# Cross-attention kernel: transposed Q, K and V projections, operands placed by DMA, a context load in four pieces

### What does this kernel compute?

```python
B, L, C, S = 4, 256, 256, 1601; NH, KVH, HD, GROUPS = 32, 8, 8, 4
q = hidden_state @ Wq + bq
k = encoder_hidden_state @ Wk + bk
v = encoder_hidden_state @ Wv + bv
q = q.reshape(b, l, KVH, GROUPS, HD).transpose(0, 2, 3, 1, 4)
k = k.reshape(b, s, KVH, HD).transpose(0, 2, 1, 3)
v = v.reshape(b, s, KVH, HD).transpose(0, 2, 1, 3)
scores = jnp.einsum('bkgld,bksd->bkgls', q, k) / sqrt(HD)
scores = scores + encoder_attention_mask[:, :, None, :, :]
attn = jax.nn.softmax(scores, axis=-1)
out = jnp.einsum('bkgls,bksd->bkgld', attn, v)
...   # output projection, layer norm, then the mixing block (256 steps per head, gates, feed-forward)
```

### What was edited?

The projections of q, k and v are computed transposed, with the channels on the partitions: the columns of the weights are first put in another order on GpSimd, q's bias enters as a matmul with a row of ones, and that of k and v on ScalarE at the eviction. So the bf16 parts come out with channels on the partitions, and 24 DMA transfers per batch (6 terms, 2 halves, q and k) put them on their rows of q_t and k_t, which now exist twice. The transposes of the stacks, the copies of repeated terms and VectorE's evictions of the preparation are gone; V gets transposes of its own. The preparation has 15 rounds where it had 25, placed every 5 positions of the order where it was 6. The splits are in-place and in pieces; in batch 0 they run on VectorE, otherwise on GpSimd. The context load is four transfers with a semaphore each. Two masks are reduced on VectorE (absolute maximum), two on ScalarE as before. The maximum's matmuls contract 48 rows and the scores' 51, where both had 64. The diff, cut to its core:

```diff
-PREP = ([("ctxT", n, "act") for n in range(CTX_ROUNDS)] + [("xT", 0, "act"), ("q", 0, "dve")]
-        + [("kv", n, "dve") for n in range(KV_ROUNDS)])
-for _u in range(UNITS):
-    PREP += [("qT", _u, "act"), ("kT", 2 * _u, "act"), ("kT", 2 * _u + 1, "dve")]
-PREP_ACT = sum(r[2] == "act" for r in PREP)
-PREP_DVE = len(PREP) - PREP_ACT
-BEFORE_UNITS = len(PREP) - 3 * UNITS
...
+CTX_ROUNDS, KV_ROUNDS, VT_ROUNDS = -(-ST // 2), -(-S // BANK), -(-ST // 8)
+PREP = [("xT", 0), ("ctxT", 0), ("ctxT", 1), ("q", 0), ("ctxT", 2), ("kv", 0), ("ctxT", 3), ("ctxT", 4), ("kv", 1),
+        ("ctxT", 5), ("ctxT", 6), ("kv", 2), ("kv", 3), ("vT", 0), ("vT", 1)]
+PREP_AT = {step: n for n, step in enumerate(PREP)}
+CTX_USED = PREP_AT["ctxT", CTX_ROUNDS - 1] + 1
+PLACED = 2 * 2 * TERMS * 16
...
+        at = split_at = start + LEAD + PREP_START
+        for k in range(2 * TERMS):
+            add(start + UNIT + TURN + 1 + 2 * k, "place", b + 1, 0, ("q", *divmod(k, TERMS)))
+            add(start + 2 * UNIT + TURN + 1 + 2 * k, "place", b + 1, 0, ("k", *divmod(k, TERMS)))
+        for n, (what, i) in enumerate(PREP):
             add(beside_values(at), "prep", b + 1, 0, n)
+            if what in ("q", "kv"):
+                split_at = max(split_at, at + 4)
+                for k in range(5):
+                    add(split_at, "split", b + 1, 0, (what, 5 * i + k))
+                    split_at += 2
...
+    for n in range(PREP_AT["vT", 0]):
+        if PREP[n][0] == "q":
+            first += [("mask_max", 0, batch, 0) for batch in range(2)]
         first.append(("prep", 0, 0, n))
-        if n in (CTX_ROUNDS + 1, BEFORE_UNITS - 1):
-            first += [("split", 0, int(n == BEFORE_UNITS - 1), k) for k in range(5)]
-        if n in (CTX_ROUNDS + 1, CTX_ROUNDS + 3, BEFORE_UNITS, BEFORE_UNITS + 2):
-            batch = (CTX_ROUNDS + 1, CTX_ROUNDS + 3, BEFORE_UNITS, BEFORE_UNITS + 2).index(n)
-            first += [("mask_sum", 0, batch, lt) for lt in range(LT)]
-    first.append(("v_copy", 0, 0, 0))
+        what, i = PREP[n]
+        if what in ("q", "kv"):
+            first += [("split", 0, 0, (what, 5 * i + k)) for k in range(5)]
+        if what == "q":
+            first += [("place", 0, 0, ("q", *divmod(k, TERMS))) for k in range(2 * TERMS)]
+    first += [("mask_sum", 0, batch, lt) for batch in range(2, B) for lt in range(LT)]
+    first += [("place", 0, 0, ("k", *divmod(k, TERMS))) for k in range(2 * TERMS)]
...
+            def place(eng, b, what, half, term):
+
+                rows = slice(SPLIT * half + HD * term, SPLIT * half + HD * (term + 1))
+                if what == "q":
+                    eng.wait_ge(q_split, 5 * (b + 1))
+                else:
+                    eng.wait_ge(k_clear, 1)
+                    eng.wait_ge(k_split, 5 * KV_ROUNDS * (b + 1))
+                if b == 1:
+                    eng.wait_ge(mask_summed, (B - 2) * LT)
+                if b > 1:
+                    eng.wait_ge(sc_full, E_PER_UNIT * UNITS * (b - 1))
+                    eng.wait_ge(max_done, A_PER_UNIT * UNITS * (b - 1))
+                if what == "q":
+                    eng.dma_start(q_t[rows, b % 2, :, :, :], q_part[:, Q_PART[term], half, :]).then_inc(operands_in[b % 2], 16)
+                else:
+                    eng.dma_start(k_t[rows, b % 2, :, 0:S], k_part[32 * half:32 * (half + 1), K_PART[term], :]).then_inc(operands_in[b % 2], 16)
...
-                    sp.dma_start(x_bat[:], x[b, :, :].rearrange("(t p) c -> p t c", p=P)).then_inc(ctx_loaded, 16)
-                    sp.dma_start(ctx_nat[:, 0:ST - 1, :],
-                                 ctx_in[b, 0:(ST - 1) * P, :].rearrange("(t p) c -> p t c", p=P)).then_inc(ctx_loaded, 16)
-                    sp.dma_start(ctx_nat[0:SLAST, ST - 1, :], ctx_in[b, (ST - 1) * P:S, :]).then_inc(ctx_loaded, 16)
+                    sp.dma_start(x_bat[:], x[b, :, :].rearrange("(t p) c -> p t c", p=P)).then_inc(x_loaded, 16)
+                    for n, loaded in enumerate(ctx_loaded):
+                        lo, hi = 4 * n, min(4 * n + 4, ST)
+                        r = rows_of(hi - 1)
+                        sp.dma_start(ctx_nat[0:r, lo:hi, :],
+                                     ctx_in[b, lo * P:(hi - 1) * P + r, :].rearrange("(t p) c -> p t c", p=r)).then_inc(loaded, 16)
...
+                for kind, b, _, n in FIRST:
+                    if kind == "place":
+                        place(sp, b, *n)
+                sp.wait_ge(prep_done, CTX_USED)
...
+                pool.wait_ge(weights_in, 48)
+
+                for half in range(2):
+                    for j in range(CT):
+                        pool.tensor_copy(wq_p[:, j, half * P:(half + 1) * P].rearrange("p (d u g) -> p d u g", d=HD, u=UNITS),
+                                         wq[:, j, :].rearrange("p (u half g d) -> p half d u g", u=UNITS, half=2, d=HD)[:, half]).then_inc(wq_ready, 1)
+                    pool.tensor_copy(wkv[:, :, 32 * half:32 * (half + 1)].rearrange("p j (d u) -> p j d u", d=HD),
+                                     wk[:].rearrange("p j (u half d) -> p half j d u", half=2, d=HD)[:, half]).then_inc(wq_ready, 1)
...
-                def split(batch, which, step):
-
-                    full, rest, aug, parts, done = (
-                        (q_f[:], q_rest, q_aug[:], Q_PART, q_split),
-                        (k_f[:].rearrange("p t n -> p (t n)"), k_rest, k_aug[:], K_PART, k_split))[which]
-
-                    def left(k):
-                        value = full if k == 0 else rest[:]
-                        return value.rearrange("p (h d) -> p h d", d=HD)
-
+                def split(batch, what, step):
+
+                    i, step = divmod(step, 5)
                     k = step // 2
-                    part = block_of(aug, parts.index(k))
+                    if what == "q":
+                        full, part, done, at = q_f[:], q_part[:, k], q_split, 5 * batch
+                    else:
+                        lo, hi = BANK * i, min(BANK * (i + 1), S)
+                        full, part, done, at = kv_t[0:SPLIT, lo:hi], k_part[:, k, lo:hi], k_split, 5 * (KV_ROUNDS * batch + i)
                     if step:
-                        pool.wait_ge(done, 5 * batch + step)
+                        pool.wait_ge(done, at + step)
                     else:
-                        pool.wait_ge(prep_dve, PREP_DVE * batch + (1 + KV_ROUNDS if which else 1))
+                        pool.wait_ge(prep_done, len(PREP) * batch + PREP_AT[what, i] + 1)
+                        pool.wait_ge(operands_in[(batch - 1) % 2], PLACED * ((batch + 1) // 2))
                     if step % 2 == 0:
-                        pool.tensor_copy(part, left(k)).then_inc(done, 1)
+                        pool.tensor_copy(part, full).then_inc(done, 1)
                     else:
-                        pool.tensor_tensor(left(k + 1), left(k), part, ALU.subtract).then_inc(done, 1)
-
-                pool.wait_ge(operands_clear, 4)
-                for kind, batch, u, n in FIRST + STEADY:
-                    if kind == "turn":
+                        pool.tensor_tensor(full, full, part, ALU.subtract).then_inc(done, 1)
...
                         elif what == "q":
-                            pe.wait_ge(prep_act, PREP_ACT * batch + CTX_ROUNDS + 1)
-                            for lt in range(LT):
+                            after("xT", 0)
+                            for jo in range(CT):
                                 for j in range(CT):
-                                    mm = pe.matmul(out[:, lt * C:(lt + 1) * C], x_t[:, j, lt * P:(lt + 1) * P], wq[:, j, :],
-                                                   start=(j == 0), stop=(j == CT - 1))
+                                    mm = pe.matmul(out[:, jo * L:(jo + 1) * L], wq_p[:, j, jo * P:(jo + 1) * P], x_t[:, j, :],
+                                                   start=(j == 0), stop=False)
+                                mm = pe.matmul(out[:, jo * L:(jo + 1) * L], bq_p[:, jo * P:(jo + 1) * P], ones_row[:], start=False, stop=True)
                         elif what == "kv":
-                            for t in range(4 * i, min(4 * i + 4, ST)):
-                                r = rows_of(t)
-                                for j in range(CT):
-                                    mm = pe.matmul(out[0:r, (t % 4) * P:(t % 4 + 1) * P], ctx_t[:, j, t * P:t * P + r],
-                                                   wkv[:, j, :], start=(j == 0), stop=(j == CT - 1))
-                        elif what == "qT":
-                            if i == 0:
-                                pe.wait_ge(q_split, 5 * (batch + 1))
-                                pe.wait_ge(q_copied, batch + 1)
-                            for hh in range(GROUPS):
-                                for lt in range(LT):
-                                    pair = q_aug[:, lt, UH * i + 2 * hh:UH * i + 2 * hh + 2, :].rearrange("p h c -> p (h c)")
```

(128 more changed lines are left out.)

130 lines of the change are left out of this document (45 added, 85 removed).

### What does the profiler show before the change?

The page is one execution under the profiler, slowest core; times in us unless marked ns, Lnnn a source line. Parts: engine busy times, 40 slices in busy tenths (PEclk is TensorE's granted clock), DMA queues, the critical chain, the costliest instruction groups (busy, mean ns, idle before and its releaser), DMA issues. The chain is left out here.

```text
span 927.0 us, 13699 instructions
## 1 busy us (share of the span) xinstructions
PE 786.1 (85%) x5179; PEld 342.5 (37%) x5179; DVE 709.3 (77%) x1299; ACT 566.8 (61%) x1062; POOL 165.8 (18%) x219
## 2 busy tenths in 40 slices
PE   3388999898999899999989999898858988966878
PEld 3332233322224222223422222222145656755666
DVE  2199878799887889988779999993046769858756
ACT  3712867888886888888698888888831221010132
POOL 2500023000001300001220000005123324543200
PEclk9755999999999999999999999999987989978889
DMA  8802000011100002010000000000000000000001
GB/s 307 262 2 80 13 1 1 2 43 42 72 1 2 1 1 85 7 66 2 2 1 2 2 2 1 1 2 2 1 1 0 1 1 0 1 1 0 1 0 46
DMA packets 18027, 24.50 MB, mean 26 GB/s; under 512 B 2972, under 2 KB 16424, under 8 KB 17960
## 3 DMA queue, kind: packets, MB, share of 16 engines
q1 hardware_dynamic: 17528, 23.40, 7.4%
q10 hardware_dynamic: 432, 0.20, 0.1%
HBM read 22.35 MB, written 1.05 MB: 25 GB/s over the span
## 5 line engine op out<-in xcount | busy, mean ns | idle before, releaser
L847 DVE TENSOR_REDUCE max_part<-p_ring 128x1 f32<-128x512 f32 x768 | 470.3, 682 | 38.0 <-PE p_ring L617 35.5
L759 ACT ACTIVATE probs<-p_sc 128x512 f32<-128x512 f32 (+1 forms) x832 | 434.3, 600 | 92.0 <-PE p_sc L649 91.9
L649 PE MATMUL p_sc<-q_t,k_t 64*128 64x512 bf16 (+1 forms) x832 | 255.2, 385 | 54.2 <-ACT probs L759 50.9
L617 PE MATMUL p_ring<-k_t,q_t 64*128 64x512 bf16 (+1 forms) x1024 | 265.4, 351 | 7.5 <-issue 4.4
L669 PE MATMUL p_pv<-probs,v_aug 128*32 128x512 f32 (+1 forms) x1664 | 223.3, 609 | 0.1
L649 PEld LDWEIGHTS p_sc<-q_t,k_t 64*128 64x128 bf16 (+1 forms) x832 | 64.8, 95 | 330.4 <-ACT probs L759 267.1
L617 PEld LDWEIGHTS p_ring<-k_t,q_t 64*128 64x128 bf16 x1024 | 69.4, 95 | 53.3 <-DVE max_part L847 36.5
L453 POOL TENSOR_TENSOR max_split<-neg_max,zeros 128x16 bf16<-128x16 f32 x16 | 3.6, 223 | 338.8 <-DVE neg_max L857 338.8
L1477 DVE TENSOR_TENSOR_SCAN states<-w_all,states,kv_in 128x256 f32<-128x256 f32 x64 | 48.6, 831 | 0.3
L669 PEld LDWEIGHTS p_pv<-probs,v_aug 128*32 128x32 f32 (+1 forms) x1664 | 32.8, 108 | 41.3 <-issue 31.3
L1119 PE MATMUL bank<-mixed,w_t 128*128 128x256 f32 x128 | 33.9, 412 | 9.1 <-issue 9.1
(11 more groups left out here) (172 smaller groups left out, 790.1 us busy)
## 6 DMA issues: line engine op xcount, KB each, us to landing
mask<-in_mask_Bx1xSxS_ff_dram SPq DMA_DIRECT2D x4, 1601.0 KB, 9.1
ctx_nat<-in_ctx_dram SPq DMA_DIRECT2D x4, 1536.0 KB
probs<-in_mask_Bx1xSxS_ff_dram SPq DMA_DIRECT2D x1, 1601.0 KB, 17.1
w_nat<-in_mask_Bx1xSxS_ff_dram SPq DMA_DIRECT2D x1, 1601.0 KB, 20.5
x_bat<-in_x_dram SPq DMA_DIRECT2D x4, 256.0 KB
x_nat<-in_x_dram SPq DMA_DIRECT2D x1, 1024.0 KB
out_dram<-o_nat SPq DMA_DIRECT2D x4, 256.0 KB, 2.1
q_t<-max_t SPq DMA_DIRECT2D x32, 6.0 KB
```

The costliest lines, as they stand in the source:

```text
L617: mm = pe.matmul(out[:, at:at + s1 - s0], q_t[rows, u, h, lt * P:(lt + 1) * P], k_t[rows, u, s0:s1], start=True, stop=not masked)
L649: mm = pe.matmul(out, k_t[rows, u, t * P:t * P + r], q_t[rows, u, heads, :], start=True, stop=not masked)
L759: act.activation(probs[0:r, t_buf(u, t), score_tile(j), :], p_sc[0:r, e % SCORE_BUFFERS, :], ACT.Exp).then_inc(exp_done, 1)
L847: ins = dve.tensor_reduce(max_part[:, lt, half, hh, k:k + 1], sc, AX.X, ALU.max)
```

### How long did it take before?

| | before |
|---|---|
| time, median of 3 | 925.75 us |
| the profiled execution | 928.78 us |
| its span | 927.0 us |
| TensorE matmul busy | 786.1 us (85%) |
| VectorE busy | 709.3 us (77%) |
| ScalarE busy | 566.8 us (61%) |
| GpSimd busy | 165.8 us (18%) |
| mean granted TensorE clock | 0.932 |

### What happened to the run time?

The kernel now needs 1.5% less time.

The changed kernel takes 912.72 us (median of 4 runs, 909.25 to 914.61), against 926.0 us for the kernel before in the same rounds: a ratio of 0.985, 95% interval 0.982 to 0.988. It is about 13 us faster.

What follows compares the result with a forecast made beforehand. The prediction took TensorE to bound the kernel where a preparation runs (busy 46.52 of 50 us), and had VectorE at 48.40 of 50 elsewhere. Its sum was 925.75 - 15 - 3 - 2 = about 906 us, range 892 to 919.

Steps and rivals of the forecast that it cites:

- 15 us of gain in the steady part: Steady part, the three later preparations: 5 us less per batch, 15 us in all.
- 3 at the start: Start up to the first row-maximum matmul: it comes at 44 us instead of 47.01, 3 us gained.
- 2 in unit 0: Unit 0 loses the transposes threaded through it: 2 us gained.
- must be issued and land before the matmul: Start: 24 placement transfers precede the first maximum matmul, still put at 44 us; no separate size given.
- The flag: Start: written at 42.65 us before; with two masks checked on VectorE it was to come sooner, by no stated amount.
- The way to lose that was named: Start and steady part: placements queue behind masks, first maximum at 57 us, steady delays, 932 us in all; slower had chance 0.07.
- its second half: Steady part of that losing case: placements or in-order GpSimd splits hold back the next maxima, eating the rest of the gain.
- the net streaming time of TensorE: Steady part, per batch: 12.8 us leave TensorE, 6.4 and 3 us are added, about 3.5 us of its time remain saved.
- VectorE's own load stays a floor: Steady part: VectorE's own load limits the gain, so 5 us per batch were counted.
- ten fewer stops in the shared ring: Steady part, per batch: fewer stops in the shared ring, beside the 3.5 us of TensorE time; no separate size given.
- ScalarE loses the term copies and operand evictions: Steady part: ScalarE is freed of these copies and evictions; no separate size given.
- 13.9 us of idle time in front of VectorE's K evictions: Steady part: VectorE loses its preparation work and waits such as 13.9 us in front of k_f; no separate gain given.

### Why was the prediction right in its total and wrong in its parts?

**The main cause.** The kernel is faster because the rounds of K and Q transposes are gone from the steady part: units 1 to 15 take 526.6 us instead of 554.9, 28.3 us less. Nine of a batch's twelve rounds ran in two units that now hold no preparation, and those pairs of units gained 24.2 of the 28.3 us. With nine such rounds put back in each of three periods (a bank of the four-bank ring in PSUM, transposes and emptying copies) the pairs lost 19.0 us again, and the kernel took 929.5 us instead of 912.7: no net gain was left. The other three rounds per batch were not put back. Against the 28.3 us stand 17.5 us at the start, where the first maximum waits for the DMA placements of batch 0; without the K placements of that batch the kernel took 894.66 us.

**The total was right, by luck.** 906 us was forecast with a range of 892 to 919, and 912.7 was measured. But the sum was 15 us of gain in the steady part, 3 at the start and 2 in unit 0, and the terms were +28.3, -17.5 and +1.7, with 1.7 more behind the last maximum that nobody had forecast. Two large errors cancelled.

**The start was wrong, in sign.** The prediction had the first maximum at 44 us, 3 us sooner than before, though it said that 24 placement transfers "must be issued and land before the matmul". The flag did come early, at 38.1 us. The term that was sized too small is the landing: the prediction gave it no bytes and no rate. The 12 Q transfers are issued from 27.7 us and the 12 K transfers from 36.9 to 46.1; the last lands, and the first maximum starts, at 64.5. Without the K transfers of batch 0 it started at 47.9 us. With the placements alone in the queue it started at 60.8, and the DMA engines moved 65 to 71 GB/s where the input loads moved 315. As an estimate from these numbers, 12 transfers of 64 KB and 12 of 100 KB are 2.0 MB, which at 66 GB/s take some 30 us from the first issue, 18 of them for K: that ends near 58 us, and the last landing came at 60.8 with the placements alone in the queue and at 64.5 with loads behind them. The way to lose that was named, placements behind the masks and a first maximum at 57 us, was even too mild; what did not come was its second half, delays in the steady part. There the placements are hidden, as units of 32.05 us beside a DMA share of 0.26 show.

**The loads behind the placements were a side cost.** With the loads of batch 1 held back until all placements had landed the kernel took 907.2 us instead of 912.7, with the first maximum 3.7 us sooner; 2.2 us of the rest are unit 1, whose granted clock was 0.83 instead of 0.76, as it was also with the loads left where they were. The loads' own cost is 2.4 to 3.7 us, for a change of one line.

**The clock was not in the forecast.** It stayed at 0.50 until 115.5 us after the change, against 90.7 before, and unit 1 took 41.5 us at a mean granted clock of 0.76, where it took 39.3 at 0.83. In the other direction, two short stretches at 0.50 in the steady part of the kernel before (3.4 us each, in the execution profiled) have no counterpart after, and account, by an estimate, for about 2.5 of the 28.3 us: the unit in which they fall took 38.8 and 38.6 us with them and 37.4 without.

**The steady part had the right mechanism and half the size.** 5 us per period were forecast, 10.25 measured. The forecast took the net streaming time of TensorE, 3.5 us, and added a little, since "VectorE's own load stays a floor". What was too small:

- TensorE work is not hidden behind VectorE even where VectorE is 98% busy. In the two units without preparation 96 dead transposes per period added 4.9 us per period and took the kernel back to 926.4 us. That this comes from the two engines' waiting on each other through the ring's four banks is my reading.
- A round costs more than its matmuls. The emptying copies of nine rounds alone, on ScalarE and VectorE and with no TensorE work, added 2.9 us to the pair of units, and the kernel took 919.2 us. The whole nine rounds added 6.4 us: 0.7 us per round. As an estimate, their 63 transposes at the price above (4.9 us for 96) are 3.2 us, which with the 2.9 for the copies makes 6.1: that leaves next to nothing for the bank of the ring itself. The prediction named "ten fewer stops in the shared ring" and "ScalarE loses the term copies and operand evictions", and gave them about 1.5 us in all.
- In that pair 2.2 us are left. Some 1.4 are the clock, as said above. The last 0.8 may be ScalarE's copies of repeated K terms, 2.4 us of ScalarE time that the dead rounds did not put back; this was not run.

**VectorE's waits were a poor clue.** The prediction cited 13.9 us of idle time in front of VectorE's K evictions. With VectorE made to stop at the five projection rounds of each batch, two additions at each, the two units concerned took 1.5 us more per period, and the kernel 914.4 us instead of 912.7, a difference inside the intervals. That is about all that these two units had gained (1.6 us per period), and a seventh of the 10.25. Where those rounds run TensorE is the limit (36.48 of 39.61 us busy), so a waiting VectorE cost little.

**The narrower contraction gave nothing.** A unit without preparation takes 32.05 us in both kernels, with 64 contraction rows and with 48 and 51.

**Unit 0** gained 1.7 us where 2 were forecast.

### What carries over to other kernels?

Price a transfer that ends a wait by its bytes over the rate that such transfers reach, and not by its issue time; here a placement from SBUF to a few partitions ran at a fifth of the rate of a full load, which is free when hidden and 17 us when not. When two engines are both some 90% busy or more and feed each other through a small ring, do not take one of them for the floor: here work put back on TensorE, and copies put back on the engines that empty the ring, both came back as time. And check a total against its parts: unit ends in the trace show in one column that a small gain can be a large gain and a large loss.

### What did the runs show of the hardware?

SBUF-to-SBUF placements onto 8 partitions moved 65 to 71 GB/s at a DMA share of 0.52 to 0.55, so the low rate went with half-idle DMA engines and not with full ones, and it was the same for packets of 512 bytes (66 GB/s) and of 3,202 (67 GB/s). Once context loads ran beside them, the share was 1.03 from 46 to 60 us but the sum only 103 GB/s, as the window of the kernel after shows:

```profile
46.00:60.00 14.00, 0.00 (x0) 0.00 (x0) 0.00 (x0) 0.00 (x0) 0.00 (x0) 0.50 1.03 103
```

Together they moved a third of what the loads moved alone. The windows also show the granted TensorE clock at 0.50 while the engine idles there, which is the lower of its two levels (1.2 of 2.4 GHz); it came back only at 115.5 us, 51 us after TensorE had begun to work again.

In the one run whose first matmul behind the branch did not wait for placements, and in the kernel before, that matmul started 1.6 us after the end of a 16 KB instruction load; with the DMA engines full (share 1.00 to 1.14) it came 10.7 us after the engine's matmul before it, and with the loads done (share 0.16) 4.4 us.
